# Left scores of the last 1,536 tokens: spread over the partitions by TensorE and ScalarE, or by two DMAs through device memory

### What is the reference?

```python
# x: (2048, 256) f32; adj: (2048, 2048), 0/1 in f32, about 1.6% ones; W_sa, W_gcnb: (256, 256)
def gnn(x, adj, W_sa, a_sa, W_gcnb, b_gcnb, Wa, ba, Wb, bb):
    attn_a = sigmoid(concat([adj @ x, x], axis=1) @ Wa.T + ba)
    attn_b = sigmoid(concat([adj @ x, x], axis=1) @ Wb.T + bb)
    h = x @ W_sa
    s_left, s_right = h @ a_sa[0, :256], h @ a_sa[0, 256:]
    scores = s_left[:, None] + s_right[None, :]
    e = where(adj != 0, exp(-leaky_relu(scores, 0.01)), 0.0)
    x_a = (e / (sum(e, axis=1, keepdims=True) + 1e-5)) @ h
    x_b = adj @ (x @ W_gcnb) + b_gcnb
    return sigmoid(attn_a * x_a + attn_b * x_b)

out = x + gnn(maximum(layernorm(x), 0), adj, ...)
```

### What was edited?

Only the first group's 512 left parts still go through TensorE and ScalarE. For the others, SyncE waits, after piece 3's transposes, for all of `own`, writes its left column of blocks 4 to 15 as 1,536 single floats into a row in device memory, waits for that, and reads the row into all 128 partitions of `left_all`; stage 2 and the later ones wait for this second DMA. The factor 1/LIFT, a power of two which the copies applied, now goes onto the weights that make the left part, by one more small VectorE instruction.

```diff
@@ sync @@
             for k in range(PIECES):
                 turn_piece(k)
+                if k == 3:
+                    sp.wait_ge(own_ready, JB)
+                    with nc.allow_non_contiguous_dma(reason="a column of each partition becomes a row"):
+                        sp.dma_start(left_row.rearrange("(j p) -> p j", p=P),
+                                     own[:, GROUP:JB, LEFT]).then_inc(row_stored, 16)
+                    sp.wait_ge(row_stored, 16)
+                    sp.dma_start(left_all[:, GW:N], left_row.unsqueeze(0).broadcast_to([P, N - GW])).then_inc(rest_spread, 16)
@@ scalar @@
-            def take_left(g):
-                act.wait_ge(left_spread, g + 1)
-                nc.scalar.activation(left_all[:, g * GW:(g + 1) * GW], spread_out[g][:, :], ACT.Copy,
-                                     scale=1.0 / LIFT).then_inc(left_ready, 1)
+            def take_left():
+                act.wait_ge(left_spread, 1)
+                nc.scalar.activation(left_all[:, 0:GW], spread_out[:, :], ACT.Copy).then_inc(left_ready, 1)
...
-            for g in range(1, GROUPS):
-                take_left(g)
             for n in range(6, ALL):
@@ vector, argument(n) @@
                 if t == 0:
-                    dve.wait_ge(left_ready, s * ROWS // GW + 1)
+                    if s * ROWS < GW:
+                        dve.wait_ge(left_ready, 1)
+                    else:
+                        dve.wait_ge(rest_spread, 16)
@@ vector, the weights @@
-            nc.vector.tensor_copy(w_cat[:, :, SELF + LEFT:CAT],
-                                  small_out[:, 16:16 + 2 * DC].rearrange("p (c k) -> p c k", c=DC)
-                                  ).then_inc(w_cols_ready, 1)
+            heads = small_out[:, 16:16 + 2 * DC].rearrange("p (c k) -> p c k", c=DC)
+
+            nc.vector.tensor_scalar(w_cat[:, :, SELF + LEFT:SELF + RIGHT], heads[:, :, 0:1], 1.0 / LIFT, None, ALU.mult)
+            nc.vector.tensor_copy(w_cat[:, :, SELF + RIGHT:CAT], heads[:, :, 1:2]).then_inc(w_cols_ready, 1)
@@ tensor @@
-            def spread_left(g):
-                pe.wait_ge(own_ready, GROUP * (g + 1))
-                if g >= 1:
-                    pe.wait_ge(unit_hi_taken, UNITS)
-                    pe.wait_ge(unit_lo_taken, UNITS)
-                for b in range(GROUP):
-                    j = g * GROUP + b
-                    last = nc.tensor.transpose(spread_out[g][:, b * P:(b + 1) * P],
+            def spread_left():
+
+                pe.wait_ge(own_ready, GROUP)
+                for j in range(GROUP):
+                    last = nc.tensor.transpose(spread_out[:, j * P:(j + 1) * P],
                                                own[:, j, LEFT:LEFT + 1].broadcast_to([P, P]), ident[:, :])
                 last.then_inc(left_spread, 1)
...
                 elif s == 1:
-                    pe.wait_ge(left_ready, GROUPS)
+                    pe.wait_ge(left_ready, 1)
...
             sum_tile(5)
-            for g in range(1, GROUPS):
-                spread_left(g)
             for n in range(6, ALL - CLOSING):
```

More of the change, by code:

```diff
@@ L124, in graph_layer @@
         hnT_out = bank[4:6]
-        spread_out = [bank[6], bank[0], bank[1], bank[2]]
+        spread_out = bank[6]
         w_saT_out = bank[6]
@@ L164, in graph_layer @@
         left_spread = sem("left_spread")
+        row_stored = sem("row_stored")
+        rest_spread = sem("rest_spread")
         left_ready = sem("left_ready")
@@ L226, in part_of @@
             return s + (rows[0] if s == LAST else 0)
+        left_row = nc.dram_tensor("left_row", (N - GW,), f32, kind="Internal").ap()
         x_rows = x.rearrange("(b p) d -> p b d", p=P)
@@ L458, in _ @@
             h_high(4)
-            take_left(0)
+            take_left()
             h_high(5, 6)
@@ L920, in _ @@
             h_products(4)
-            spread_left(0)
+            spread_left()
             h_products(5, 6, 7)
```

### What does the profiler show before the change?

One profiled execution on the slowest core, in us unless ns is written; L12 is line 12 of the kernel. 1 busy time (PEld: TensorE's weight loads), 2 busy tenths in 40 slices (PEclk: granted clock), 3 DMA queues, 4 the chain that ended last, 5 costly groups with the idle time before them and its releaser, 6 DMA issues.

```text
span 203.3 us, 4459 instructions
## 1 busy us (share of the span) xinstructions
PE 192.4 (95%) x1563; PEld 189.2 (93%) x1563; DVE 179.6 (88%) x322; ACT 153.8 (76%) x348; POOL 136.9 (67%) x118
## 2 busy tenths in 40 slices
PE   6998698999999999999999999999999999999990
PEld 7888687999999999999999999999999999999990
DVE  2579669856788999999999999999999999999983
ACT  2657679857799996996699769886978797879401
POOL 1461442532579769966986798689859994998570
PEclk9999999999999999999999999999999999999998
DMA  5949985264066646765676568646796675210011
GB/s 165 329 65 162 123 161 112 55 102 107 0 102 110 101 110 103 161 102 109 98 173 111 93 108 165 126 83 124 151 94 115 118 158 109 48 52 3 0 53 52
DMA packets 43485, 21.91 MB, mean 108 GB/s; under 512 B 34620, under 2 KB 39368, under 8 KB 43464
## 3 DMA queue, kind: packets, MB, share of 16 engines
q1 hardware_dynamic: 38656, 13.11, 28.6%
q0 software_dynamic: 4352, 8.39, 28.2%
q10 hardware_dynamic: 456, 0.14, 0.3%
HBM read 19.54 MB, written 2.10 MB: 106 GB/s over the span
## 4 chain that ended last, share of the span: by engine, by line
PE 64%; issue 12%; POOL 10%; DVE 8%; ACT 4%; POOLq 1%; DVEq 0%
PE bank L891 12%; PE bank L893 11%; PE bank L892 11%; PE bank L877 11%; PE bank L878 11%; POOL e_lo L316 6%; PE bank L816 4%; PE bank L769 3%; DVE e_hi L596 2%; POOL xn L297 1%; DVE hnT_lo L563 1%; DVE score L589 1%; ACT hnT_hi L383 1%; POOLq L62 1%; ACT h_hi L389 1%
## 5 line engine op out<-in xcount | busy, mean ns | idle before, releaser
L316 POOL TENSOR_TENSOR e_lo<-score,e_hi 128x512 fp32r<-128x512 f32 x64 | 100.5, 1570 | 44.2 <-DVE e_hi L596 42.9
L891 PE MATMUL bank<-h_hi,e_hi 128*128 128x258 f32 x256 | 73.1, 285 | 0.5 <-POOL e_lo L316 0.4
L893 PE MATMUL bank<-h_hi,e_lo 128*128 128x258 f32 x256 | 72.2, 282 | 0.0
L892 PE MATMUL bank<-h_lo,e_hi 128*128 128x256 f32 x256 | 71.9, 281 | 0.0
L596 DVE CAST e_hi<-score 128x512 fp32r<-128x512 f32 x64 | 68.5, 1071 | 1.9 <-ACT score L414 1.9
L408 ACT ACTIVATE score<-score,own 128x256 f32<-128x256 f32 x128 | 58.4, 507 | 14.9 <-DVE score L589 13.5
L877 PE MATMUL bank<-g_hi,adjT 128*128 128x258 f32 x256 | 64.3, 283 | 1.0 <-ACT g_hi L396 1.0
L878 PE MATMUL bank<-g_lo,adjT 128*128 128x258 f32 x256 | 64.2, 283 | 0.0
L589 DVE SCALAR_TENSOR_TENSOR score<-adj_turned,left_all 128x512 f32<-128x512 bf16 x64 | 57.7, 902 | 0.0
L891 PEld LDWEIGHTS bank<-h_hi,e_hi 128*128 128x128 f32 x256 | 48.3, 188 | 1.5 <-POOL e_lo L316 1.3
L877 PEld LDWEIGHTS bank<-g_hi,adjT 128*128 128x128 f32 x256 | 48.4, 189 | 1.2 <-issue 1.2
(11 more groups left out here) (71 smaller groups left out, 211.5 us busy)
## 6 DMA issues: line engine op xcount, KB each, us to landing
adj_cast<-in_adj_dram POOLq DMA_DIRECT2D x16, 512.0 KB, 6.0
out_dram<-y SPq DMA_DIRECT2D x7, 256.0 KB, 2.4
x_sb<-in_x_dram SPq DMA_DIRECT2D x3, 512.0 KB, 7.0
x_sb<-in_x_dram SPq DMA_DIRECT2D x2, 256.0 KB, 2.9
adj_turned<-adj_cast SPq DMA_TRANSPOSE x32, 2.8
w_sa_sb<-in_L_gnn_W_sa_dram SPq DMA_DIRECT2D x1, 256.0 KB, 4.5
w_cat<-in_L_gnn_W_gcnb_dram SPq DMA_DIRECT2D x1, 256.0 KB, 4.9
out_dram<-y SPq DMA_DIRECT2D x2, 128.0 KB, 1.7
```

The costliest lines, as they stand in the source:

```text
L316: nc.gpsimd.tensor_tensor(e_lo[:, n % RING], score[:, n % SCORE_RING], e_hi[:, n % RING].bitcast(f32), ALU.subtract).then_inc(e_lo_ready, 1)
L891: nc.tensor.matmul(acc[:, 0:SUM], hi, h_hi[:, j, :], start=j == 0, stop=False)
L892: nc.tensor.matmul(acc[:, 0:D], hi, h_lo[:, j, :], start=False, stop=False)
L893: last = nc.tensor.matmul(acc[:, 0:SUM], lo, h_hi[:, j, :], start=False, stop=j == JB - 1)
```

### What were the times without the change?

| what | value |
|---|---|
| time, median of three runs | 205.34 us |
| time of the profiled execution | 205.34 us |
| its span | 203.3 us |
| TensorE busy | 192.4 us (95%) |
| VectorE, ScalarE, GpSimd busy | 179.6, 153.8, 136.9 us |
| granted TensorE clock, mean | 0.996 |
| the transposes that spread left parts (L845) | 16, median 273 ns each as recorded |
| the ScalarE copies of the spread rows (L400) | 4, median 598 ns each |
| an adjacency piece from its issue to landing | cast 6.0 us, transpose 2.8 us |
| DMA busy share from 50 to 55 us, 55 to 60, 60 to 65 | 0.02, 0.55, 0.60 |

### What was expected?

The prediction took TensorE to bound the kernel where the change acts: 205.34 - 1.22 (transposes removed) + 0.05 (extra VectorE instruction) = 204.17 us, given as 204.2 us, between 203.7 and 204.9 us.

### Faster or slower?

The kernel now needs 2.7% more time.

The changed kernel took 210.96 us, the median of four runs (210.79 to 211.28), against 205.43 us for the kernel before in the same comparison: ratio 1.0273, 95% interval 1.0254 to 1.0292. It is 5.5 us slower. The span went from 203.3 to 208.9 us.

A forecast was written before the change was run, and what follows sets the result against it.

The forecast's parts named there:

- TensorE is busy in every microsecond, so what leaves its queue comes off the end: TensorE, busy throughout 40 to 120 us, bounds the kernel there; work removed from its queue should shorten the total time.
- The term of -1.22 us: Twelve transposes between tiles 5 and 6, from 56.15 to 57.37 us on TensorE, vanish: 1.22 us saved.
- The three ScalarE copies gone will help the exponentials: ScalarE loses three copies, 1.6 us in all, which helps the exponentials VectorE waits for after 58 us.
- What is added lies off the path: SyncE's row store takes 3 to 6 us, the broadcast about 6.0 us, landed by 56 to 62 us; no cost.
- The first reader has room: The broadcast's first reader, tile 16's argument, starts at 68.89 us; TensorE comes to that tile only near 81 us.
- The extra VectorE instruction, 0.05 us: At most 0.15 us long, it can delay the second group's normalisation; counted as 0.05 us added.
- The way to the other side: Single-float store over 15 us holds piece 4's transposes; VectorE, then TensorE wait in stage 2; about 207 us; slower: 0.05.
- The ring: Ring of three adjacency pieces; in the slower case it never regains its lead after piece 4's transposes are held.

### Why was the prediction wrong?

The forecast was 204.2 us, 1.2 us faster; the kernel took 210.96 us, 5.5 us slower.

**The main cause is the store of 1,536 single floats into device memory.** With the same store made of 192-byte pieces, and both DMAs and both waits kept, the kernel took 205.42 us, level with the kernel before (205.24 us in that comparison). The single floats cost in two ways. First, nothing was moved by any DMA engine from 52 to 60 us, and the cast of the adjacency piece that stage 2 needs, issued at 56.07 us, did not move until then: it landed after 10.3 us instead of 5.9. Second, SyncE issued the broadcast of 0.8 MB only at 61.15 us, after a wait of 10.8 us, so that it met this piece's cast and transposes.

With the store alone the kernel took 207.98 us, with an equally late broadcast alone 207.19 us, with neither 205.16 us: the two parts, 2.8 and 2.0 us, make up 4.8 of the 5.8 us between the last figure and 210.96. The rest appears only when both are there. The traces show more of the way from a late cast to a late piece. With the store alone the transposes were issued 3 us late, at 64.63 us, just as the next piece's cast was issued, and they took 7.0 and 6.5 us instead of 3.5 and 4.6, with no broadcast at all. In the changed kernel they were issued at 66.38 us, with the broadcast still ahead of them until 69.9 us and the next cast, issued at 64.86 us, beside them; they took 8.2 and 7.8 us. How much of this the next cast costs, and how much the broadcast, wasn't separated.

The count of the floats isn't the whole of it. The same 1,536 floats, with each partition's twelve sent to neighbouring addresses, took 207.37 us, 2.1 us above the kernel before: SyncE waited 10.3 us, but the cast moved from 58 us, and VectorE waited 3.3 us for the piece instead of 6.2. Half as many floats took 206.76 us: SyncE again waited 10.8 us, but the cast wasn't held. Why the completion of such a store comes some 9 us after its last packet, and why the order shifts the cast, stays open.

The Trainium skill, "DMA: Bandwidth & Descriptors", section "Back-pressure in remote DMA", says that "Stalled writes stall the source SDMA engine's other queues too"; it says so of transfers between cores. The share of 0.00 from 52 to 60 us, with a cast outstanding on another queue from 56.07 us, looks alike for a store to device memory, but this trace doesn't show that it is the same thing, and with 768 floats the cast moved from 57 us while the store was as late. The same page, section "Specifications", gives 512 bytes as the least transfer at full rate, with a read-modify-write below it. Here 192-byte pieces, also below it, landed in 1.7 us, so being under that size was not enough to hurt; 4-byte pieces did.

Step by step:

- *TensorE is busy in every microsecond, so what leaves its queue comes off the end.* Wrong: with the transposes and copies gone and no DMA added, the kernel took 205.16 us against 205.24, and the interval of that ratio (0.9968 to 1.0022) leaves out a gain of 1.2 us. The term of -1.22 us measured about zero. TensorE was working off a backlog. It needs 160 x 0.12 = 19.2 us for a stage, while successive stages were 19.9 us apart on VectorE, in every stage without a wait for a DMA, in every trace. By these figures the backlog melted by 0.7 us each stage; in the kernel before TensorE already waited 0.18 us at 162 and at 182 us, and with the transposes gone it waited so at 122, 142, 162 and 182 us. The waits of its weight loads for the low part rose from 1.3 to 2.5 us, about by the work removed.
- *What sets the pace instead.* VectorE, whose work on a stage takes 19.9 us, and whose casts take turns with GpSimd. In the kernel before, the cast of the high part took 0.41 us at 104.35 us, with GpSimd's low part over at 104.41, and 1.52 us at 105.29 us, where the low part ran from 105.14 to 106.52 us; the argument and the cast of a tile repeat every 2.04 us. The Trainium skill, "SBUF — State Buffer", section "SBUF: two separate sides", calls the port pair that the two engines share "an exclusive lock", and the long casts, which end just after GpSimd's operation does, agree with it.
- *The three ScalarE copies gone will help the exponentials.* VectorE's waits for them, 1.9 us in three pieces from 59 to 66 us, did go, but its 64 casts then took 70.6 us instead of 68.5. With no DMA added the first reading of sums came at 63.05 us instead of 63.30, with TensorE's first adjacency matmul, at 34 us, 0.28 us earlier too: nothing was won.
- *What is added lies off the path: the row lands in 3 to 6 us, the broadcast by 56 to 62 us, with nothing behind them.* Wrong, and the step behind the 5.5 us. No row stood behind the 3 to 6 us; SyncE waited 10.8 us. The broadcast, sized after a cast at 6.0 us, landed after 8.7 us, at 69.9 us (4.0 us in an empty stretch). And the cast, on another queue, was taken to be independent of the store.
- *The first reader has room: the argument of tile 16 starts at 68.89 us, and TensorE comes to that tile 12 us later.* The wrong cushion. VectorE did not wait for the row; it waited for piece 4 of the adjacency, whose landing the forecast never set against its reader. In the kernel before, its second transpose was issued at 63.8 us and took 4.6, so it landed at 68.4 us, 0.5 us ahead of the argument at 68.89 us. And the room on TensorE's side was worth nothing, because VectorE sets the pace. VectorE's waits for piece 4 were 1.83, 3.31 and 6.18 us in the kernels with a late broadcast, with the store alone and with the whole change; the stage then lasted 20.74, 22.22 and 25.05 us instead of 19.95. The stage is longer by the wait less 1.0 to 1.1 us each time. One small instruction right after the awaited argument gives that back: it took 1.26 us in the kernel before and 0.16 us in all three kernels that waited, where GpSimd's low part was over by then (timeline of VectorE, kernel before and changed kernel):

```profile
69.50 1.26 DVE L616 TENSOR_SCALAR one_plus<-exp_neg 128x4 f32<-128x4 f32 x1
...
76.15 0.16 DVE L628 TENSOR_SCALAR one_plus<-exp_neg 128x4 f32<-128x4 f32 x1
```

- *The extra VectorE instruction, 0.05 us.* Right in size: from the copy of the weight columns to the next work it took 1.21 us instead of 1.14 with the change in and no DMA added.
- *The way to the other side: the store takes over 15 us, and VectorE, then TensorE wait in stage 2; about 207 us.* The place was right, the way was not. SyncE was free again at 61.5 us, before piece 4's transposes were due; the store held the cast on another queue, and for that it needed no 15 us. The ring did regain its lead: VectorE waited for no later piece. The size was 4.0 us short.

The lengthened stage, 25.05 - 19.95 = 5.1 us, and a first stage that ended 0.4 us later (63.68 instead of 63.30 us, of which 0.3 us stands already near 8 us, before any changed instruction) make the 5.5 us. TensorE's own wait of 3.6 us at 80 us is not to be added, nor what followed it: the granted clock fell to 0.50, the lower level of 1.2 GHz, from 80 to 86 us, after TensorE had stood still from 76.8 us. The reading of sums had moved by 5.48 us at the end of that stage (83.25 to 88.73 us) and by 5.54 us at the last one (191.91 to 197.45 us), so the slow clock put TensorE behind again, by an estimated 3 us (26 matmuls in 6 us, where 50 fit at 0.12 us), but did not hold VectorE up. TensorE itself next stood still at 167.7 us, 5.5 us after the first time in the kernel before.

### What carries over to other kernels?

An engine at 100% may only be working off a backlog: compare what it needs for one stage with the distance between stages on each other engine, and look whether its waits come back near the end. Before adding a DMA, count its contiguous pieces and not its bytes, and look at what is issued on any queue until it lands. Slack of a transfer is its own landing, not the median, against its first reader on the engine that sets the pace.

### What was not expected of the hardware?

- 1,536 single floats, 6 KB, kept SyncE waiting 10.8 us, and 768 of them 10.8 us as well, while 128 pieces of 192 bytes, 24 KB, landed in 1.7 us. The wait doesn't go with the bytes or, between these two, with the count. The packets of the single floats were all moved by 52 us, within 2 us; the rest of the wait is in no record of the DMA engines, so where it is spent stays open.
- Only the store of 1,536 floats held a cast on another queue (8.4 to 10.3 us instead of 5.7 to 6.0). What in the path holds it wasn't tried.
- The same broadcast took 4.0 us in an empty stretch, 5.5 to 5.9 us beside the usual traffic and 7.1 to 8.7 us when it also met a held cast.
